# Attention a in a hybrid block: level scores by four 32-row head groups, one masked copy over four banks

### What does this kernel compute?

```python
x = x + attn_a(layernorm(x))   # 4 heads of 32; decayed linear attention
x = x + ffn(layernorm(x))      # 8 experts, top 2
x = x + attn_b(layernorm(x))   # 16 heads, Taylor feature map
x = x + ffn(layernorm(x))

# attn_a, after the projections (q_exp, k_exp > 0, w a decay of each channel):
def step(carry, inp):
    A, z = carry
    qt, kt, vt = inp
    A = w[None, :, :, None] * A + kt[..., None] * vt[..., None, :]
    z = w[None] * z + kt
    S = jnp.einsum('bhd,bhde->bhe', qt, A)
    return ((A, z), (S, z))
att = (S / sum(qh * Z)).reshape(B, T, C)
return (g * att) @ Wo.T
```

### What was edited?

- The score matmul of a level is cut in four, one for each head: 32 rows of keys (row group h) against 32 rows of queries of 64 columns, into bank h. Two levels share the four banks (256 columns each). A chunk had one matmul of 128 rows and 256 columns.
- `qlev` holds each query once (256 columns a level in place of 1,024), and `whead` is gone.
- `klev` and `qlev` have a place of their own for each of the five levels, and GpSimd computes all that it has of them in `a_products`; before, it waited for the matmuls of the level two before.
- One `copy_predicated` takes a level out of all four banks (128 x 1,024 elements) after the matmuls of both levels of a pair; before, there were four of 128 x 256. The mask is stored for four chunks.
- TensorE starts the first pair after the banks of the lags, the k transposes and the denominator were read, and each next pair after both copies of the pair before.
- The turns of the four strings are others, so the steps of the phases are interleaved in another order.

```diff
@@ -87,10 +87,7 @@
 
     a = [("a_q", 1), ("a_k", 2), ("a_v", 3), ("a_vT", 0), ("a_g", 1), ("a_qT", 2), ("a_kT", 3),
          ("a_r0", 0), ("a_r1", 1), ("a_r23", 2), ("a_den", 3), ("a_ks", 0)]
-    for i in range(len(LEVELS)):
-        a += [(f"a_s{i}_{u}", 2 * (i % 2) + u) for u in range(2)]
-        a += [("a_u", 2)] if i == 1 else []
-    a += [("a_y", 2), ("a_o", 3)]
+    a += [("a_u", 4), ("a_y", 2), ("a_o", 3)]
     f = [("f_xT", 5), ("f_l", 6)]
     for i in range(NT):
         f += [("f_gT", 5)] if i == 4 else [("f_b", 5)] if i == 6 else []
@@ -139,13 +136,13 @@
           "b0_f1": ((STEPS_B, 0), (STEPS_F, 1), (STEPS_N, 1)), "b1_g0": ((STEPS_B, 1), (STEPS_F, 0), (STEPS_M, 0)),
           "a0_g1": ((STEPS_A, 0), (STEPS_F, 1), (STEPS_M, 1)), "g1": ((STEPS_F, 1),)}
 TURNS = {
-    "first": "2020220121211331111112311111111112112",
-    "a1_f0": "010111110011100111110010011100010110101101111011110202020",
-    "b0_f1": "0010001000000101100110101101001100000110000110000101001000110101100010100000111000001001000020000020"
+    "first": "0002111322112111112111311111121123212",
+    "a1_f0": "001010111111101011111111011000110100111100110110010022020",
+    "b0_f1": "1001000001000010111001010100100101001100000111000010100001100110100001001000101100001001000000200002"
              "00020000",
-    "b1_g0": "1000010001000010101011001101000101000110000111000011010000101100110200010000011010000100100000200000"
+    "b1_g0": "1010000100010001111010101001001001021000100001110000101000010101011000010000011001001000100000000200"
              "00000020",
-    "a0_g1": "001100111110011110111001000011001101110121111011110102020",
+    "a0_g1": "001010111111001111011110200101001110111010101011110102200",
 }
 
 
...
@@ -200,10 +197,9 @@
         hsel = sb("hsel", [P, 4, P], F32R)
         causal = sb("causal", [P, P])
         headsum = sb("headsum", [P, P])
-        whead = sb("whead", [P, HA, 64])
         pairsel = sb("pairsel", [P, 32])
         half, sgn = sb("half", [P, 1]), sb("sgn", [P, 1])
-        lmask = sb("lmask", [P, len(LEVELS), 64], U8)
+        lmask = sb("lmask", [P, len(LEVELS), CH * 64], U8)
         mhalf, phalf = sb("mhalf", [P, 16]), sb("phalf", [P, 8])
         lneps, overc = sb("lneps", [P, CH]), sb("overc", [P, 8])
         rows2 = sb("rows2", [P, 4, 2])
@@ -251,8 +247,9 @@
         z, qz, ylag = cut(16), cut(17), cut(18)
         ytmp = cut(19, 3)
 
-        qlev = cut(0, 4).rearrange("p (a n) -> p a n", a=2)
-        klev = sb("klev", [P, 2, T])
+        qlev = cut(0, 3)[:, 0:len(LEVELS) * HALF].rearrange("p (i n) -> p i n", n=HALF)
+        klev01 = sb("klev", [P, 2, T])
+        klev = [klev01[:, 0, :], klev01[:, 1, :], cut(3), cut(4), cut(6)]
         qst, kst = cut(23), cut(24)
         kstT = cut(25).rearrange("p (c n) -> p c n", c=CH)
         rden, ysum, gr, att = cut(26), cut(27), cut(28), cut(29)
...
@@ -406,10 +404,8 @@
         def q_times_w(i):
 
             n = 2 ** LEVELS[i]
-            blocks = T // (2 * n)
-            w = whead[:, :, 0:n].unsqueeze(1).broadcast_to([P, blocks, HA, n])
-            q = halves(qe, LEVELS[i], True).unsqueeze(2).broadcast_to([P, blocks, HA, n])
-            return qlev[:, i % 2, :].rearrange("p (b h n) -> p b h n", h=HA, n=n), q, w
+            w = wpow[:, 0:n].unsqueeze(1).broadcast_to([P, T // (2 * n), n])
+            return qlev[:, i, :].rearrange("p (b n) -> p b n", n=n), halves(qe, LEVELS[i], True), w
 
         def at_of(h, j):
 
...
@@ -530,10 +526,8 @@
             def a_klev(i):
 
                 n = 2 ** LEVELS[i]
-                if i >= 2:
-                    pool.wait_ge(filled(f"a_s{i - 2}_1"), k.done(f"a_s{i - 2}_1"))
                 w = wrev[:, P - n:P].unsqueeze(1).broadcast_to([P, T // (2 * n), n])
-                pool.tensor_tensor(halves(klev[:, i % 2, :], LEVELS[i], False), halves(ke, LEVELS[i], False), w, ALU.mult)\
+                pool.tensor_tensor(halves(klev[i], LEVELS[i], False), halves(ke, LEVELS[i], False), w, ALU.mult)\
                     .then_inc(k.gives("a_klev"), 1)
 
             def a_products():
@@ -541,19 +535,15 @@
                 pool.wait_ge(drained("a_kT"), k.done("a_kT"))
                 w = wrev[:, 1:P + 1].unsqueeze(1).broadcast_to([P, CH - 1, P])
                 pool.tensor_tensor(chunks(kst)[:, 0:3, :], chunks(ke)[:, 0:3, :], w, ALU.mult).then_inc(k.gives("a_kst"), 1)
-                a_klev(0)
-                a_klev(1)
+                for i in range(len(LEVELS)):
+                    a_klev(i)
+                    if i >= 2:
+                        pool.tensor_tensor(*q_times_w(i), ALU.mult).then_inc(k.gives("a_qlev_pool"), 1)
 
             def a_kends():
 
                 w = wpow[:, 1:P + 1].unsqueeze(1).broadcast_to([P, CH - 1, P])
                 pool.tensor_tensor(chunks(qst)[:, 1:, :], chunks(qe)[:, 1:, :], w, ALU.mult).then_inc(k.gives("a_qst"), 1)
-
-            def a_level(i):
-                if i >= 1 and i + 1 < len(LEVELS):
-                    a_klev(i + 1)
-
-                    pool.tensor_tensor(*q_times_w(i + 1), ALU.mult).then_inc(k.gives("a_qlev_pool"), 1)
 
             def a_state():
 
...
@@ -793,17 +783,24 @@
                 transposes("a_ks", lambda c: kst[:, cs(c)], count=3)
 
             def a_level(i):
-                pe.wait_ge(S("a_klev"), k.at("a_klev", i + 1))
-                q = "a_qlev" if i < 2 else "a_qlev_pool"
-                pe.wait_ge(S(q), k.at(q, i + 1 if i < 2 else i - 1))
-                for c in range(CH):
-                    use = f"a_s{i}_{c // 2}"
-                    if c % 2 == 0:
-                        pe.wait_ge(drained(use), k.before(use))
-                    ins = mm(bank_of(use)[:, c % 2 * 256:(c % 2 + 1) * 256], klev[:, i % 2, cs(c)], qlev[:, i % 2, c * 256:(c + 1) * 256],
-                             start=True, stop=True)
-                    if c % 2:
-                        ins.then_inc(filled(use), 1)
+                if i % 2:
+                    return
+                if i == 0:
+                    for use in ("a_ks", "a_r1", "a_r23", "a_den"):
+                        pe.wait_ge(drained(use), k.done(use))
+                else:
+                    pe.wait_ge(S("a_levd"), k.at("a_levd", i))
+                for l in range(i, min(i + 2, len(LEVELS))):
+                    pe.wait_ge(S("a_klev"), k.at("a_klev", l + 1))
+                    q = "a_qlev" if l < 2 else "a_qlev_pool"
+                    pe.wait_ge(S(q), k.at(q, l + 1 if l < 2 else l - 1))
+                    for c in range(CH):
+                        at = l % 2 * HALF + c * 64
+                        for h in range(HA):
+                            r = slice(32 * h, 32 * h + 32)
+                            ins = mm(bank[h][:, at:at + 64], klev[l][r, cs(c)], qlev[r, l, c * 64:(c + 1) * 64], start=True, stop=True)
+                            if c == CH - 1:
+                                ins.then_inc(k.gives("a_levf"), 1)
 
             def a_state():
 
@@ -816,7 +813,7 @@
             def a_y():
                 pe.wait_ge(S("a_states"), k.at("a_states", 2))
                 pe.wait_ge(S("a_qst"), k.at("a_qst", 1))
-                pe.wait_ge(drained("a_s4_1"), k.done("a_s4_1"))
+                pe.wait_ge(S("a_levd"), k.at("a_levd", len(LEVELS)))
                 pe.wait_ge(drained("a_y"), k.before("a_y"))
                 for c in range(CH):
                     if c:
...
@@ -1011,7 +1007,8 @@
             def s_pow():
                 dve.wait_ge(S("causal"), 1)
                 dve.wait_ge(S("pool_setup"), 2 * len(LEVELS) + 2)
-                copy(lmask[:, :, :], lmask_f)
+                for c in range(CH):
+                    copy(lmask[:, :, c * 64:(c + 1) * 64], lmask_f)
 
                 dve.wait_ge(S("w"), 1)
                 copy(wpow[:, 1:2], decay[:, 1:2])
...
@@ -1140,18 +1133,15 @@
                     dve.wait_ge(S("a_pmat"), k.at("a_pmat", 1))
                 else:
 
-                    dve.wait_ge(drained(f"a_s{i - 1}_1"), k.done(f"a_s{i - 1}_1"))
+                    dve.wait_ge(S("a_levd"), k.at("a_levd", i))
+                dve.memset(unread[:, i % 2 * 2:i % 2 * 2 + 1], 0.0)
+                dve.wait_ge(S("a_levf"), k.at("a_levf", HA * min(i - i % 2 + 2, len(LEVELS))))
+                dve.memset(unread[:, i % 2 * 2 + 1:i % 2 * 2 + 2], 0.0)
                 n = 2 ** LEVELS[i]
-                m = lmask[:, i, :].rearrange("p (b n) -> p b n", n=n).unsqueeze(2).broadcast_to([P, 64 // n, HA, n])
-                for u in range(2):
-                    use = f"a_s{i}_{u}"
-                    dve.wait_ge(filled(use), k.done(use))
-                    dve.memset(unread[:, i % 2 * 2 + u:i % 2 * 2 + u + 1], 0.0)
-                    for c in range(2):
-                        o = pmat[:, :, 2 * u + c, :].rearrange("p h (b u n) -> p b u h n", u=2, n=n)[:, :, 1, :, :]
-                        d = bank_of(use)[:, c * 256:(c + 1) * 256].rearrange("p (b h n) -> p b h n", h=HA, n=n)
-                        ins = dve.copy_predicated(o, m, d)
```

(20 more changed lines are left out.)

### What did one profiled run look like?

The page is one execution under the profiler, slowest core; times in us unless marked ns, Lnnn a source line. Parts: engine busy times, 40 slices in busy tenths (PEclk is TensorE's granted clock), DMA queues, the critical chain, the costliest instruction groups (busy, mean ns, idle before and its releaser), DMA issues. The chain is left out here.

```text
span 661.0 us, 11572 instructions
## 1 busy us (share of the span) xinstructions
PE 562.4 (85%) x3696; PEld 405.0 (61%) x3696; DVE 418.2 (63%) x1120; ACT 269.1 (41%) x617; POOL 233.3 (35%) x205
## 2 busy tenths in 40 slices
PE   0684799799999899996699479979999889999596
PEld 0453589567665566663489358956576466665385
DVE  8795687575556754666695659577455674566431
ACT  2400342167661486632323043216755166671142
POOL 5244148400336003444148215920133400335023
PEclk9879799999999999999699789999999999999799
DMA  8000000000000000000000100000000000000000
GB/s 282 9 1 0 1 1 1 1 1 2 1 1 2 0 1 2 1 19 15 1 0 1 40 1 1 0 1 1 1 1 1 1 1 1 1 1 17 3 1 17
DMA packets 6663, 7.28 MB, mean 11 GB/s; under 512 B 696, under 2 KB 5824, under 8 KB 6336
## 3 DMA queue, kind: packets, MB, share of 16 engines
q1 hardware_dynamic: 6592, 6.38, 3.1%
HBM read 5.33 MB, written 1.05 MB: 10 GB/s over the span
## 5 line engine op out<-in xcount | busy, mean ns | idle before, releaser
L870 PE MATMUL bank<-w,big 128*128 128x128 f32 x1024 | 127.3, 277 | 3.0 <-DVE big L1254 2.6
L664 ACT ACTIVATE big<-bank,cols 128x512 f32<-128x512 f32 x128 | 87.4, 698 | 102.3 <-PE bank L746 101.3
L870 PEld LDWEIGHTS bank<-w,big 128*128 128x128 f32 x1024 | 121.0, 192 | 11.6 <-issue 8.1
L580 POOL TENSOR_TENSOR x<-x,big 128x512 f32<-128x512 f32 x32 | 43.7, 1365 | 154.5 <-DVE x L1245 129.2
L580 POOL TENSOR_TENSOR x<-x,part 128x512 f32<-128x512 f32 x28 | 37.6, 1343 | 92.5 <-DVE part L1254 92.3
L744 PE MATMUL bank<-fxh,w1h 128*128 128x512 f32 x128 | 61.0, 476 | 1.1 <-ACT big L664 1.0
L925 PE MATMUL bank<-big 128*64 128x512 f32 (+3 forms) x384 | 57.0, 439 | 0.0
L585 POOL TENSOR_TENSOR rr<-ssv,mhalf 128x16 f32<-128x16 f32 x16 | 46.6, 2910 | 25.3 <-DVE ssv L1314 25.3
L1306 DVE TENSOR_TENSOR big<-bank,vpre 128x512 f32<-128x512 f32 x32 | 22.1, 692 | 49.7 <-PE bank L925 49.4
L746 PE MATMUL bank<-fxh,w1l 128*128 128x512 f32 x128 | 52.0, 406 | 0.0
L745 PE MATMUL bank<-fxl,w1h 128*128 128x512 f32 x128 | 51.9, 406 | 0.0
(11 more groups left out here) (223 smaller groups left out, 1078.0 us busy)
## 6 DMA issues: line engine op xcount, KB each, us to landing
x<-in_x SPq DMA_DIRECT2D x4, 256.0 KB, 3.1
big<-in_w1L SPq DMA_DIRECT2D x1, 1024.0 KB, 7.3
w<-in_w2L SPq DMA_DIRECT2D x1, 1024.0 KB, 9.7
result<-xout SPq DMA_DIRECT2D x4, 256.0 KB, 2.4
big<-in_WbvT SPq DMA_DIRECT2D x1, 512.0 KB
wbo<-in_WboT SPq DMA_DIRECT2D x1, 512.0 KB
xn<-in_x SPq DMA_DIRECT2D x2, 256.0 KB, 9.4
wa_all<-in_WaT SPq DMA_DIRECT2D x1, 320.0 KB, 3.9
```

What stands on the lines that cost most here:

```text
L580: pool.tensor_tensor(y[:, :, :], x[:, :, :], part[n % 2], ALU.add).then_inc(k.gives("f_acc"), 1)
L664: act.activation(hbuf[:, i % HBUF, :], bank_of(use)[:, :], ACT.Relu, bias=b1c[:, i:i + 1]).then_inc(drained(use), 1)
L870: ins = mm(bank_of(use)[:, cs(c)], hbuf[:, i % HBUF, cs(c)], w2[:, i, :], start=(i == 2 * n), stop=(i > 2 * n))
```

### How long did it take before?

| | before |
|---|---|
| median of 3 runs | 662.33 us |
| the profiled execution, device time | 662.73 us |
| its span | 661.0 us |
| TensorE matmul busy | 562.4 us (85%), 3,696 instructions |
| TensorE weight load busy | 405.0 us (61%) |
| VectorE busy | 418.2 us (63%), 1,120 instructions |
| ScalarE busy | 269.1 us (41%), 617 instructions |
| GpSimd busy | 233.3 us (35%), 205 instructions |
| granted TensorE clock, mean | 0.957 |

### What was expected?

The prediction took TensorE, busy 85% of the span, to bound the kernel. From 662 us it took 9 us of saved level matmul time and added 1 us, giving 654 us, range 640 to 669.

### What happened to the run time?

Change in run time: +0.94%.

The changed kernel takes 668.09 us (667.64 to 668.44, 7 runs), the kernel before 662.37 us (658.48 to 664.77, 7 runs). The ratio is 1.0094, 95% interval 1.0063 to 1.0125: slower by about 1%. The forecast of 654 us had the wrong sign: 8 us faster was expected, and it is nearly 6 us slower.

What follows compares the result with a forecast made beforehand.

Steps and rivals of the forecast that it cites:

- An instruction at 45 ns, 640 of them 29 us, so TensorE gives back 9 us.: Level matmuls on TensorE: 640 small instructions at 45 ns (30 to 55) replace 160 taking 38.0 us; saves 9 us (3 to 19).
- quarter to an eighth: Level instructions' columns compared with attention b's 512-column score matmuls at 82 ns each; basis for the 45 ns estimate.
- the sum 662 - 9 + 1 = 654: Whole kernel: 662 us before, less 9 us of TensorE time, plus 1 us, gives the forecast 654 us.
- In the first batch the new chain costs back 3 to 5 us: First batch's levels: pairs wait for both copies, the first for the denominator's bank to be read; costs 3 to 5 us.
- 3 to 5 us gained there: First batch, where nothing overlaps: levels no longer wait for GpSimd's product of the level before; saves some 3 to 5 us.
- The one of 2.75 us: First batch before the change: a level's wait for GpSimd's product of the level before, 2.75 us, forecast to go.
- In the other three the expert matmuls fill such gaps for the most part: Later three batches: expert matmuls mostly fill the new chain's gaps if the new turns place them well; no separate size.
- The sum's + 1 us: Whole kernel: 1 us added in the forecast sum after the 9 us saving, without a separate working.
- The way to the other side that was named: Level matmuls: 128-column weight loads make instructions 65 ns, 42 us in all; copies idle TensorE 2 us more each batch: 674 us.

### Why was the prediction wrong?

**The main cause.** In the changed kernel TensorE is granted its low clock (0.50, 1.2 GHz) for 99 us of the span instead of 57 us, above all through the first batch's levels (0.51 from 39.4 to 63.3 us; from 40 to 60 us 0.50, for 0.98 before the change). With TensorE's waits at the levels filled by 22 useless matmuls of 512 columns, 13 of them in the first batch, the kernel took 661.5 us instead of 668.1, level with the kernel before (ratio 0.9998, 0.9968 to 1.0027), and the first batch's part fell from 63.6 to 57.5 us. So it is shown that the clock took 6.6 us, which is the whole slowdown, but less than half of the 14 us between forecast and measurement. Why the 8 us of forecast gain didn't come at an even clock stays open (below).

**"An instruction at 45 ns, 640 of them 29 us, so TensorE gives back 9 us."** The mechanism was right and the term too small: 24.8 us, 13.2 us less; at the full clock 32 ns each, 20.6 us in all. The "quarter to an eighth" of columns behind it was misread: 64 are an eighth of the 512 that it started from. Four row groups do run side by side: with 128 rows in every instruction, otherwise the same, each took 114 ns. The Trainium skill, TensorEngine Tiling (Array Packing), section Theoretical Speedup, gives up to 4 times for a dimension of at most 32; here it was 18.30 / 5.15 = 3.6 times.

**The step that failed** is the next one, from TensorE's work saved to time saved: the sum 662 - 9 + 1 = 654 held all other work at its old pace and every saved microsecond of it as time saved. That other work took 16.5 us more TensorE time, instruction for instruction the same. Busy time in the low stretches rose from 39.5 to 74.0 us, half of which is what the low clock costs, 17.2 us more as an estimate, while the levels' saving at the full clock is 17.4 us. The profile before had the warning: its clock fell below 1.00 only in the stretches with attention a and at the very end, and during the first batch's levels it stood at 0.98.

**"In the first batch the new chain costs back 3 to 5 us" against 3 to 5 us gained there.** The waits were named rightly. The one of 2.75 us, behind GpSimd's product of 2.32 us (the forecast wrote 2.35), is gone. The first levels waited 5.37 us, because the reciprocal had to read the denominator's bank first, and the next two groups 1.12 and 2.77 us for copies. Their own length was not the harm: with the clock held up by filler, the way from the first level to the output matmuls is 16.8 us, shorter than the 21.1 us before the change (from 41.5 to 62.6 us). The level matmuls alone account for that (5.15 us for 9.78), so the two terms cancelled about as forecast. At the low clock it is 22.7 us. The term that was missing is what such waits do to the clock behind them: it fell during the 5.37 us wait (at 39.4 us) and did not rise while the short level matmuls ran.

**"In the other three the expert matmuls fill such gaps for the most part."** Partly. The three stretches with attention a among the experts became 2.3, 0.6 and 0.8 us shorter, where the levels alone save about 4.3 us each. In two of the three batches waits of 1.0 and 1.7 us for the last copies stayed ahead of the last level and ahead of the matmuls with v. In both the low clock followed, for 10.2 and 6.8 us, into the start of attention b, which took 3.6 and 2.5 us more. In the third, without these waits, the clock stayed at 1.00 through the levels (340 to 370 us). The sum's + 1 us stands for all this without a working of its own. With five filler matmuls in each later batch, which kept the clock at 1.00 there, attention b took 88.6 and 88.5 us for 90.5 and 89.5; before the change it was 86.9 and 87.0. So the clock accounts for 1.9 and 1.0 us of it.

**The way to the other side that was named** (65 ns an instruction, 42 us in all, and 2 us more idle a batch) didn't happen: idle time rose by 2.3 us in the whole kernel, and the levels' busy time fell. The cost of a weight load of 128 columns for 64 streamed is there: one after another, at 114 ns each, weight loads were busy for 18.0 of the 18.3 us. The row groups hide it.

**The order of the steps** (the strings of turns, which the change rewrote too) isn't what made it slower. With the order of before, the changed kernel takes 675.2 us, and the clock is low in the first batch's levels there too (0.57 from 40 to 60 us). The kernel before with the new order takes 684.1 us, in part because its levels then wait 10.7 us for GpSimd; there too the mean clock fell, to 0.938.

**What stays open.** Even level in clock (0.955 and 0.957), the kernel with filler in every batch is no faster than the one before, though TensorE's own work without the 20.9 us of filler is 551.6 us for 562.4. Waits and filler together take 11.6 us more than the idle time before, 8.1 us of it in the three stretches with attention a among the experts. Against the kernel before, the first batch's part is 5.1 us shorter, attention b behind the levels 2.6 and 2.5 us longer, and the third batch row's attention a 1.7 us longer. Of the time in attention b, 1.7 and 1.5 us remain at a clock of 1.00; a longer wait in the new order of steps would explain them, but that is only argued. Nor do these runs part how much of the clock's fall in the first batch is due to the wait ahead of the levels and how much to their instructions: the filler changed both neighbours of each level group, and the wait ahead of the first levels was never shortened by itself.

### What carries over to other kernels?

Where TensorE's granted clock moves, fewer busy microseconds on it are not time saved: read the clock of each stretch before the change, and ask what the new form leaves between and behind its waits. Here about 17 us of saved matmul time (an estimate) were paid back by the same instructions elsewhere running at half pace. A few matmuls of no use in the waits gave 6.6 us back, but only when they ended about with the waits: 33 in place of 22 left the kernel at 667.4 us, and most of that loss was in the first batch, where 18 in place of 13 made it 61.3 us long in place of 57.5.

### What did the runs show of the hardware?

- A busy TensorE did not bring its clock back. With fp32 level instructions of 64 columns and all 128 rows, each with its own weight load, it was busy for 36.3 of 40.6 us at a granted clock of 0.50 all along, while in a later batch the same instructions among the experts' ran at 1.00. The Trainium skill, TensorE: Matmul & The Clock Gate, section on the HAM clock gate, says that the default state is throttled and that activity releases it. With 18 matmuls of no use in the first batch's waits the trace agrees (18.98 of 20 us busy, clock 1.00). The stretch of 40.6 us doesn't come out by busy time in the trace alone.
- Small fp32 instructions of 64 columns cost 114 ns one after another at the full clock and 217 ns at the low one (13.89 us for 64), so the whole instruction, weight load included, takes about twice as long at the low clock. In four row groups with four banks they cost 32 ns.
- One masked copy of 128x1024 from four banks took 1.27 us, four of 128x256 took 4 x 437 ns: about 0.16 us saved for each of the three instructions that are gone.
